# A graph network kernel: 56 dense blocks instead of 55, 85 gathered groups instead of 88, and a first turn of its own

## What was changed

One more block is dense: block 55 (nodes 7040 to 7167) is taken as the *first* block of the order (`HEAD` = 1 block ahead of the others), and three groups fewer are gathered (`SKIP` = 3). Ten of the eleven turns keep five blocks and eight groups. The first turn of a later pass has six blocks and five groups: its first three slots hold three pieces each and no group. In the first pass the groups begin at quad 23 (`FIRST_GROUP_QUAD`) instead of quad 0, still five quads apart. The rest of the diff carries the new numbering through semaphore values, places, banks and node addresses.

```diff
-DB = 55
-DG = 108
+SPLIT = 55
+DB = 56
+DG = 111
+HEAD, SKIP = DB - SPLIT, DG - 108
...
+FIRST_AT = {(1, 3): (0, 3, 6, 9, 13, 20, 27, 35, 42), (2, 4): (0, 3, 6, 9, 11, 18, 25, 33, 49)}[HEAD, SKIP]
+FIRST_SHARE = [range(FIRST_AT[k], FIRST_AT[k + 1]) for k in range(SLOTS)]
 PLACE = 4
+FIRST_QUAD = HEAD * QUADS
+FIRST_GROUP_QUAD = FIRST_QUAD + 5 * SKIP
...
+        def block_nodes(d):
+
+            return (d + SPLIT if d < HEAD else d - HEAD) * WIN
+
+        def place_of(g):
+
+            return (g + SKIP) % PLACE
...
                 for g in range(GG):
-                    while c < BATCHES and 5 * g + 21 >= 32 * c:
+                    while c < BATCHES and 5 * g + FIRST_GROUP_QUAD + 21 >= 32 * c:
                         window_rows(c)
...
+                link(dve.tensor_scalar(WL[:, :], WL[:, :], -float(HEAD * WIN), None, ALU.add))
+                link(dve.tensor_scalar(WL[0:HEAD * WPB, 0:1], WL[0:HEAD * WPB, 0:1], float(DB * WIN), None, ALU.add))
...
                 def turn(i, start=False, last_turn=False):
-                    share = LAST_SHARE if last_turn else SHARE
+                    share = FIRST_SHARE if start else LAST_SHARE if last_turn else SHARE
...
                             b, m = divmod(q, AC)
-                            d = i * SIDE + b
+                            d = b if start else i * SIDE + (b + HEAD)
...
-                        gathered(i, s, last_turn)
+                        if not (start and s < SKIP):
+                            gathered(i, s, last_turn)
```

More of the change, by code:

```diff
@@ L84 @@
 PREPARE_AT = {32 * c - 22: c for c in range(1, BATCHES)}
-TURN_BATCH_AT = {-(-(32 * c - 22) // 5) * 5 + 2 + 5 * n: (c, n) for c in range(1, BATCHES) for n in range(2)}
-SETUP_FD = 6
+SETUP_FD = 8
 SETUP_ROWS = SETUP_FD + 7
@@ L100 @@
 LAST_SHARE = [range(LAST_AT[k], LAST_AT[k + 1]) for k in range(SLOTS)]
+FIRST_AT = {(1, 3): (0, 3, 6, 9, 13, 20, 27, 35, 42), (2, 4): (0, 3, 6, 9, 11, 18, 25, 33, 49)}[HEAD, SKIP]
+FIRST_SHARE = [range(FIRST_AT[k], FIRST_AT[k + 1]) for k in range(SLOTS)]
 PLACE = 4
+FIRST_QUAD = HEAD * QUADS
+FIRST_GROUP_QUAD = FIRST_QUAD + 5 * SKIP
+TURN_BATCH_AT = {32 * c - 20 + (FIRST_GROUP_QUAD - 32 * c + 22) % 5 + 5 * n: (c, n) for c in range(1, BATCHES) for n in range(2)}
 LEAD = 5
@@ L237, in build @@
         identb = sb("identb", [P, P], BF16)
-        KEYC, ADDR, MULT = (FREE3[:, k * DT:(k + 1) * DT] for k in range(3))
+        KEYC, ADDR, MULT = (FREE3[:, k * 864:(k + 1) * 864] for k in range(3))
         MRING = FREE3[:, 0:RING * (MW + WN) // 2].bitcast(BF16).rearrange("p (r c) -> p r c", r=RING)
@@ L362, in build, with dense_at @@
         DENSE_B, DENSE_T = (2, 3, 2, 3, 5), (0, 1, 0, 1, 2)
+        def dense_at(b, start):
+            if not start:
+                return b % SIDE
+            return SIDE - 1 if b == SIDE + HEAD - 1 else b % 2
         EPLACES = PS[:, 0, 0:WIN]
@@ L391, in tiles, with landed @@
                 return u * 5, 5, u * 2
-            return u * 4 + DB, 3 if isinstance(u, int) and u == TURNS - 1 else 4, u * 2 + 1
+            return u * 4 + SPLIT, 3 if isinstance(u, int) and u == TURNS - 1 else 4, u * 2 + 1
+        def block_nodes(d):
+            return (d + SPLIT if d < HEAD else d - HEAD) * WIN
+        def place_of(g):
+            return (g + SKIP) % PLACE
+        def landed(g, passes=0):
+            whole = (g + SKIP) // PLACE + (place_of(g) >= SKIP)
+            every = -(-(GG + SKIP - place_of(g)) // PLACE) - (place_of(g) < SKIP)
+            return (passes * every + whole) * 16 * TPG
         def rows_dram(ap, t0, n):
@@ L1812, in turn @@
                 def turn(i, start=False, last=False):
-                    added = i * SIDE - 1 if not start else 0
-                    share = LAST_SHARE if last else SHARE
+                    added = i * SIDE + (HEAD - 1) if not start else 0
+                    share = FIRST_SHARE if start else LAST_SHARE if last else SHARE
                     for s in range(SLOTS):
                         more = not (last and s > SLOTS - 3)
-                        if not (start and s == 0):
-                            add_window(i * SLOTS + (s - 1), (s - 1) % 2, added)
+                        if not (start and s <= SKIP):
+                            add_window(i * SLOTS + (s - 1 - SKIP), (s - 1) % 2, added)
                         for half in range(HALVES):
@@ L1835, in beside @@
                 for k in range(2):
-                    make(k, k, g0 + k + 1, f_sum, f_oh, first=DG, tiles_of=OHB)
+                    make(k, (k + SKIP) % 2, g0 + 2, f_sum, f_oh, first=DG, tiles_of=OHB)
                 ready(a)
@@ L1908, in first_pass @@
                         add_block(d - 1)
[L1909 to L1912, removed]
+                    at_group, late = divmod(q - FIRST_GROUP_QUAD, 5)
+                    if late == 0 and at_group > 0:
+                        add_group(at_group - 1)
+                        make_group(at_group + 1)
+                    i, r = divmod(q - FIRST_QUAD, SIDE * QUADS)
                     for half, r0 in enumerate((9, 25)):
-                        if i:
+                        if i > 0:
                             node_step(r - r0, half, i - 1)
@@ L2323, in turn @@
                                 pe.wait_ge(S[name], done(S, name, a))
-                            piece(d, b, m)
-                            if q == share[s][0] and not (start and s == 0):
+                            piece(d, dense_at(b, start), m)
+                            if q == share[s][0] and not (start and s <= SKIP):
                                 if s:
@@ L2390, in beside @@
                         turn_sums(d - 1)
[L2391 to L2394, removed]
+                    at_group, late = divmod(q - FIRST_GROUP_QUAD, 5)
+                    if late == 4 and at_group >= 0:
+                        gathered(at_group)
+                    i, r = divmod(q - FIRST_QUAD, SIDE * QUADS)
+                    if i > 0:
                         for half, r0 in enumerate((6, 22)):
```

62 lines of the change are left out of this document (31 added, 31 removed).

## The program it belongs to

```python
h = jnp.maximum(_layernorm(x), 0.0)
x = x + layer(h, src, dst)
```

```python
# layer 0, twice:      agg = segment_sum((x @ W0 + b0)[src], dst)
# layer 1:             out = segment_sum(x[src] @ W + b, dst) / deg
# layer 2, three times: out = segment_sum((h @ W)[src] * norm, dst)
# layer 3: e = relu(concat(h[src], h[dst]) @ Wm1 + bm1) @ Wm2 + bm2
#          m = segment_sum(e * edge_attr, dst);  then a small network over the nodes
```

## The kernel as it stood

| | |
|---|---|
| time, median of 3 runs | 7968.05 us (7967.09 to 7971.31) |
| span of the profiled execution | 7973.8 us; its time outside the span is not given |
| PE busy | 7046.0 us, 88% of the span |
| POOL busy | 5620.6 us, 70% |
| DVE busy | 3583.6 us, 45% |
| ACT busy | 1554.3 us, 19% |
| all DMA | 1268.04 MB, mean 159 GB/s |

### Its profile

The page is one execution under the profiler, slowest core; times in us unless marked ns, Lnnn a source line. Parts: engine busy times, 40 slices in busy tenths (PEclk is TensorE's granted clock), DMA queues, the critical chain, the costliest instruction groups (busy, mean ns, idle before and its releaser), DMA issues.

```text
span 7973.8 us, 144913 instructions
## 1 busy us (share of the span) xinstructions
PE 7046.0 (88%) x53210; PEld 5580.4 (70%) x53210; DVE 3583.6 (45%) x7241; ACT 1554.3 (19%) x3109; POOL 5620.6 (70%) x5798
## 2 busy tenths in 40 slices
PE   2999999899989999899989999899997888888887
PEld 1777777677767777677767777677775666666666
DVE  8888888344433333323222232233334444444443
ACT  4677777011110000000000000000001111111111
POOL 1766665677767777677767777677767777777776
PEclk9999999899999999999999999999998889999999
DMA  6333333566665656655565555666655555555554
GB/s 113 114 112 112 114 114 105 181 185 184 185 196 174 183 180 183 195 174 172 170 200 168 173 173 169 196 184 186 186 165 145 143 143 147 141 145 142 146 142 120
DMA packets 558937, 1268.04 MB, mean 159 GB/s; under 512 B 264468, under 2 KB 316247, under 8 KB 551591
## 3 DMA queue, kind: packets, MB, share of 16 engines
q1 hardware_dynamic: 278340, 779.00, 29.9%
q0 software_dynamic: 185344, 371.98, 19.4%
q10 hardware_dynamic: 94948, 113.19, 4.1%
HBM read 1076.55 MB, written 194.22 MB: 159 GB/s over the span
## 4 chain that ended last, share of the span: by engine, by line
POOL 56%; issue 18%; PE 8%; DMA 1%; DVE 1%; ACT 0%; ACTq 0%; DVEq 0%; POOLq 0%; SPq 0%
POOL GF L754 19%; POOL work L754 19%; POOL GF L743 18%; PE PS L2301 5%; PE PS L2420 1%; PE PS L2282 1%; PE PS L2357 0%; DMA GF<-newparts,SRC 0%; DMA newparts<-FREE 0%; PE PS L2379 0%; PE PS L2167 0%; DMA xres<-work 0%; DMA work<-amat 0%; PE PS L2143 0%; PE PS L2148 0%
## 5 line engine op out<-in xcount | busy, mean ns | idle before, releaser
L2301 PE MATMUL PS<-PARTS,work 128*128 128x288 bf16 x26950 | 3530.0, 290 | 39.6 <-DMA PARTS<-newparts 28.4
L2301 PEld LDWEIGHTS PS<-PARTS,work 128*128 128x128 fp8e4 x26950 | 2672.2, 99 | 720.2 <-issue 43.6
L743 POOL DMA_INDIRECT GF<-table,SRC x2262 | 2251.1, 995 | 1004.3 <-issue 667.2
L754 POOL DMA_INDIRECT GF<-newparts,SRC x1760 | 1671.4, 950 | 715.8 <-issue 534.8
L754 POOL DMA_INDIRECT work<-newparts,SRC x1735 | 1667.1, 961 | 528.8 <-issue 528.8
L2420 PE MATMUL PS<-PARTS,work 128*128 128x289 bf16 x5390 | 958.3, 288 | 0.0
L1085 ACT ACTIVATE work<-PS 128x396 fp8e4<-128x396 f32 x1760 | 832.0, 500 | 331.6 <-PE PS L2357 293.2
L1799 DVE TENSOR_REDUCE FREE<-PS 128x96 f32<-128x288 f32 x440 | 201.1, 457 | 1519.4 <-PE PS L2282 1518.3
L2228 PE MATMUL PS<-work,QW 128*96 128x512 f32 (+1 forms) x782 | 487.5, 710 | 365.6 <-DMA GF<-table,SRC 336.7
L1726 DVE TENSOR_TENSOR work<-PS,REL 128x1024 bf16<-128x1024 f32 (+1 forms) x636 | 771.6, 1214 | 0.4 <-issue 0.4
L2357 PE MATMUL PS<-FREE 128*128 128x396 bf16 x1760 | 585.5, 334 | 97.7 <-DVE FREE L1719 59.5
(11 more groups left out here) (276 smaller groups left out, 5747.3 us busy)
## 6 DMA issues: line engine op xcount, KB each, us to landing
work<-amat SPq DMA_DIRECT2D x275, 896.0 KB
work<-amat SPq DMA_DIRECT2D x275, 672.0 KB
work<-in_dst_dram SPq DMA_DIRECT2D x195, 512.0 KB
amat<-work SPq DMA_DIRECT2D x55, 1568.0 KB
work<-in_edge_attr_dram SPq DMA_DIRECT2D x195, 384.0 KB
GF<-table,SRC POOLq DMA_INDIRECT x2262
PARTS<-newparts SPq DMA_DIRECT2D x35, 1008.0 KB, 8.3
GF<-newparts,SRC POOLq DMA_INDIRECT x1760
```

What stands on the lines that cost most here:

```text
L743: pool.indirect_dma_start(G[:, k, i, 0:D], None, table_rows[a % 2], bass.IndirectOffsetOnAxis(ap=SRC[:, tile:tile + 1], axis=0)).then_inc( ...
L754: pool.indirect_dma_start(GP[g % PLACE][:, i, :], None, part_rows[a % 2], bass.IndirectOffsetOnAxis(ap=SRC[:, tile:tile + 1], axis=0)).the ...
L2301: last = pe.matmul(PS[:, DENSE_B[b], 0:PQ], AB[m][:, jj * WIN:(jj + 1) * WIN].bitcast(FP8), PARTS[:, j * PQ:j * PQ + PQ], start=(j == 0), ...
```

## On the chip

The kernel now needs 1.4% less time.

| | before | changed |
|---|---|---|
| median of the timed runs | 7969.68 us (7967.09 to 7971.55, 4 runs) | 7859.23 us (7855.38 to 7870.07, 4 runs) |
| span of the profiled execution | 7973.8 us | 7868.2 us |
| ratio to before | | 0.9862, 95% interval 0.9848 to 0.9876 |

The changed kernel is 110 us faster. 7837 had been predicted, in a range of 7822 to 7885. Most steps came as forecast; 22 us of the gain are missing, and nearly all of them in one place.

What follows compares the result with a forecast made beforehand. PE was taken to bound the first pass, POOL's gathers the later ones. Passes -137, first pass +5, set-up +0.4 sum to -131.6 us: span 7973.8 to 7842, against the median 7836.4, rounded to 7837; range 7822 to 7885.

Steps and rivals of the forecast that it cites:

- What bounds the kernel: PE sets the pace in the first pass; POOL's gathers bound the later passes, where PE has room.
- the gain of 30.2 us a pass: Passes 1 to 5: POOL issues 24 tiles fewer at 1.259 us each, if POOL stays the bound.
- The first turn: Later passes' start: POOL, four groups ahead, just doesn't stall for PE in passes 2 to 5; in pass 1 12 us.
- Catching up: After a pass's first turn PE makes up 24 us by not waiting for rows; pass 5 gains 28 us.
- the sign of being wrong: Pass 5's last turn ending more than 5 us further behind POOL's last tile than before would show the forecast wrong.
- First pass and set-up: Before pass 1: added PE work less savings from the windows' earlier fetch, +5 us (bounds 0 and +17); set-up +0.4 us.
- the early fetch: First pass: second batch of windows issued ahead of 24 gathers; saves 6.8 us of PE's stall and 2 of slow matmuls.
- The loads of blocks: Dense block loads in later passes cost nothing extra, though the cover is thin: needed 5.15 us after being asked for.
- rivals A: Block loads late in the first turn, POOL stalls some 12 us in passes 2 to 5 too: 7882 us; chance 17%.
- B: Loads late at every block border, PE the bound: slower by over 0.2% from 1.2 us a border on; chance 4%.
- The edge network: The stage after pass 5: untouched by the change, 0 us difference.

Runs made afterwards that it cites:

- Run 3: Changed kernel with the two transfers of the degrees in pass 1 moved from ahead of block 1 to behind block 40: 7851.22 us, ratio 0.9852.
- run 7: Changed kernel with one more dense block (57 dense blocks, 84 gathered groups; 49 pieces and four groups in the first turn): 7932.62 us, ratio 0.9949.
- Run 1: Changed kernel, but in pass 5 ACT loads the residual rows after staging the sums, not before: 7836.26 us, ratio 0.9833.
- run 2: Kernel before the change, with ACT's residual load in pass 5 put after the staging of the sums: 7969.86 us, ratio 1.0004.
- run 5: The changed kernel measured again without any edit, as reference: 7855.09 us, ratio 0.9855.

## Review

### Why the prediction was right where it was, and where it was wrong

- **What bounds the kernel, and the gain of 30.2 us a pass: right.** Passes 2 to 4 gained 31.4, 29.4 and 30.3 us.
- **The first turn: right.** In passes 2 to 4 POOL waited for PE at most 2.6 us in one pass, in two traces of the changed kernel. In pass 1 it waited 13.4 us where 11.9 were forecast, in four waits, and the pass gained 17.2 where 18.3 were. That the gain agrees so well is in part luck, since the same pass 1 came out up to 5.9 us shorter in other traces. Run 3 removed the late block 1 and the stall went with it; run 7 added seven pieces and the stall appeared in every pass.
- **Catching up, "it gains 28" in pass 5: this step failed.** Pass 5 gained 10.1 us. The step took PE's waits for rows as time that PE has to give away, 3.1 us a turn. They were not free: under them lay ACT's wait for the residual's store. Without the waits for rows PE came to each product earlier and stood there for ACT instead, 17.5 us in nine waits where it had been 1.2, partly with a lower granted clock behind them. So it did not catch up: the gap at the end grew by 14.1 us, and POOL waited for PE 7.9 us. That is the sign of being wrong that the prediction had named, the last turn of pass 5 ending over 5 us later behind POOL's last tile. Run 1 took the store out of the way: the nine waits went and pass 5 fell to 887.2 us. That is 34 under its time before, or 31 under that of run 2, which has the same edit; the forecast was 28. The total stayed in the range because it was wide enough for a miss of 18 us, not because the step held. The danger could have been read in the trace of before: inside the turns L2148 waited for ACT only 0.97 and 0.27 us there, but ACT stood 6.3 to 6.9 us for each store of this half, and at 5204.50 PE's weights still came 0.37 us late for ACT, after a pause of 1.89 us for rows.
- **First pass and set-up, "+5": the size was right, though the first pair of traces seemed to say +11.** At equal clock it is +5.0 and +3.1. These are differences of one pair of traces each. Of its parts, the early fetch was worth 9.2 us (forecast 8.8), so the block with its three groups less costs 12 to 14 us (forecast 12.5, and 1.9 for the rest). For one block more, run 7 had 18.4 us; why that is more was not looked into.
- **The loads of blocks, and rivals A and B: did not happen.** In the two traces of the changed kernel PE waited 1.4 and 2.8 us for blocks in pass 4, and 0.4 and 2.0 in pass 5, where it had no waits for rows left that would have given the loads time. The longest wait for a block in passes 3 to 5 was 2.8 us, once in pass 3 of run 5.
- **The edge network, "untouched": +1.9 us** in the first pair of traces. Over all traces, with the network's code the same, it lies between 1984.2 and 1991.0 us, so this is no effect of the change.

The median lies 22 us above the forecast. By the spans 26 us are missing: 18 in pass 5, 5.6 in the first stretch (the granted clock accounts for them: it is +5.0 or less at equal clock), 1.1 in pass 1 and 1.9 in the edge network.

### What to carry to other kernels

An engine's waits are not all spare time. Before a wait is counted as room, look at what each of the other releasers of the same engine does at that moment: the one that comes second is the next bound, and one timeline at the place shows how far behind it is (here 0.37 us, where the forecast meant to take 3 us a turn). Here ACT's instructions ran in the order of the program, and a load that waited for a store to land held the staging behind it for 8.8 us instead of 1.4; where the computation does not need the load, put it ahead. And where two traces of different kernels differ by less than 1% in a stage that one engine fills, compare its granted clock and its instructions per window before looking for a cause in the code.

### What the hardware did that had not been expected

- In pass 5 the store of 240 KB took 6.2 to 6.7 us from issue to the wait's end, and 8.2 us the first time (DMA 0.94 busy, 305 GB/s); that of 192 KB in the other half took 3.0 to 3.7 us.
- TensorE's granted clock in a stage that it fills to 97% has a mean of 1.00 in some executions and 0.99 in others, for the kernel before as for the changed one: 3811 matmuls in 500 us against 3788 of the same kernel, 5.9 us at the end of the first pass.
- A pause of 3.46 us was followed by 9 us at a granted clock of 0.81, in which 60 matmuls were recorded. The like window of run 1, without the pause, has a granted clock of 1.00 and 70 matmuls:

```profile
5099.00:5108.00 9.00, 8.42 (x70) 6.61 (x69) 4.84 (x10) 1.41 (x3) 7.13 (x7) 1.00 0.63 190
```
